# Attention scores of a one-layer vision transformer: query and key split into a rounded part and a remainder, products in fp32r; first two pairs of images packed per image; first layer norm scaled on ScalarE

## The edit

Queries and keys are laid out as two groups of four heads, each head on 32 rows of TensorE, its 16 rows twice. ScalarE rounds the upper 16 rows of a query to fp32r (`q_sub`), and VectorE takes that from the query, so that `q_hl` has the rounded query in 16 rows and the remainder in 16 more; the key's rounded part (`k_hi`) stands in both, and its remainder goes through VectorE (`k_raw`) and GpSimd (`k_lo`). All score products are then fp32r. `SA` uses `q_hl` and `k_hi`. `ST` adds to that a second product of `k_lo` with `q_max`, which also holds the negated maxima, so the old product with `pick` is gone. The projections of queries and keys are made twice, once per group of heads. The first layer norm of the pairs from the second on moves from GpSimd (subtract, multiply) to ScalarE (`x * rstd + offset`). The first two pairs are packed per image into three shares, two of which a DMA on ScalarE's queue brings under the first, so they use the 126-row contraction in 5 steps; `wfirst` and its two loads are gone, and `wtok` is loaded first on ScalarE's queue. The lists of all engines are written anew; the lists are left out below.

```diff
-        q = [sb(f"q{p}", [128, 2, E2, W]) for p in range(NQ)]
-        k = [sb(f"k{p}", [128, 2, W]) for p in range(NQ)]
+        q_sub = sb("q_sub", [128, G, 2, W], F32R)
+        q_hl = [sb(f"q_hl{p}", [128, 2, G, W], F32R) for p in range(NQ)]
+        k_hi = [sb(f"k_hi{p}", [128, 2, G, W], F32R) for p in range(NQ)]
+        k_raw = sb("k_raw", [128, G, 2, W])
+        k_lo = [sb(f"k_lo{p}", [128, 2, G, W], F32R) for p in range(NQ)]
+        q_max = [sb(f"q_max{p}", [128, G, W], F32R) for p in range(2)]
...
-            return (halves(packed[n][rows, s, 0:blocks(s), :])[:, :, :, 0:HALF], by_shift(raw_of(n)[rows, :], s))
+            dst = packed[n][rows, s, 0:blocks(s), :] if s else patches[n][m][0:ROWS, 0:blocks(s), :]
+            return halves(dst)[:, :, :, 0:HALF], by_shift(raw_of(n)[rows, :], s)
...
+            def offset_tokens(n):
+                pool.wait_ge(rstd_ready[0], ln_nth(n, None))
+                upto(pool, x_tok_ready[0], ln_before(0, n))
+                nc.gpsimd.tensor_tensor(offset[:, :], neg_mean[:, :], rstd[0][:, :], ALU.mult).then_inc(offset_ready, 1)
...
+            def keep_k_lo(n, g, m=None):
+                at = columns(m, 1)
+                pool.wait_ge(k_raw_ready, qk_nth(n, g, m))
+                upto(pool, score_t_done, 8 * (n - NQ + 1))
+                nc.gpsimd.tensor_scalar(k_lo[n % NQ][:, at, g, :], k_raw[:, g, at, :], mask_lo, max_row[g],
+                                        ALU.mult, ALU.add).then_inc(k_lo_ready, 1)
...
-                for s in range(1, 2 + m):
-                    dst, src = share(s, n, m)
-                    nc.scalar.activation(dst, src, ACT.Copy).then_inc(packed_act, 1)
+                dst, src = share(2, n, m)
+                nc.scalar.activation(dst, src, ACT.Copy).then_inc(packed_act, 1)
+
+            def hop_first(n, m):
+                if n == 0 and m == 0:
+                    act.wait_ge(blank_set, 1)
+                for s, done, count in ((2, packed_act, 2 * n + m + 1), (1, packed_dve, 3 * n + m + 1)):
+                    act.wait_ge(done, count)
+                    act.dma_start(patches[n][m][ROWS * s:ROWS * (s + 1), 0:blocks(s), :],
+                                  packed[n][BASE * m:BASE * m + ROWS, s, 0:blocks(s), :]
+                                  ).then_inc(first_hopped[n][m], 16)
+
+            def normalise(i, n):
+                act.wait_ge(offset_ready, n)
+                upto(act, xhat_done[i], ln_before(i, n))
+                for c in range(4):
+                    last = nc.scalar.activation(x_tok[i][:, c, :], h_tok[n % NH][:, c * D:(c + 1) * D], ACT.Identity,
+                                                bias=offset[:, c:c + 1], scale=rstd[i][:, c:c + 1])
+                last.then_inc(x_tok_ready[i], 1)
...
-            def keep_q(n, m=None):
-                act.wait_ge(q_done, ln_nth(n, m))
+            def keep_q_sub(n, g, m=None):
+                at = columns(m, 1)
+                act.wait_ge(q_done, qk_nth(n, g, m))
+                if n == 0:
+                    act.wait_ge(consts_in, 16)
+                upto(act, q_hl_ready, qk_count(n) + g - 1 if n else 0)
+                nc.scalar.activation(q_sub[:, g, at, :],
+                                     q_bank(n, m)[:, columns(m, W)].rearrange("p (m t) -> p m t", t=W),
+                                     ACT.Identity, bias=qb_hi[g], scale=mask_hi).then_inc(q_sub_ready, 1)
+
+            def keep_k_hi(n, g, m=None):
+                act.wait_ge(k_done, qk_nth(n, g, m))
                 if n == 0:
                     act.wait_ge(consts_in, 16)
                 upto(act, score_t_done, 8 * (n - NQ + 1))
-                for e, (mask, bias) in enumerate(((mask0, qb0), (mask1, qb1))):
-                    last = nc.scalar.activation(q[n % NQ][:, columns(m, 1), e, :],
-                                                q_bank(n, m)[:, columns(m, W)].rearrange("p (m t) -> p m t", t=W),
-                                                ACT.Identity, bias=bias, scale=mask)
-                last.then_inc(q_ready, 1)
-
-            def keep_k(n, m=None):
-                act.wait_ge(k_done, ln_nth(n, m))
-                if n == 0:
-                    act.wait_ge(consts_in, 16)
-                upto(act, score_t_done, 8 * (n - NQ + 1))
-                nc.scalar.activation(k[n % NQ][:, columns(m, 1), :],
+                nc.scalar.activation(k_hi[n % NQ][:, columns(m, 1), g, :],
                                      k_bank(n, m)[:, columns(m, W)].rearrange("p (m t) -> p m t", t=W),
-                                     ACT.Identity, bias=kb).then_inc(k_ready, 1)
+                                     ACT.Identity, bias=kb[g]).then_inc(k_hi_ready, 1)
...
-            def keep_neg_max(i):
-                act.wait_ge(max_t_done, i + 1)
-                upto(act, score_t_done, 4 * (i - 1))
-                nc.scalar.activation(neg_max[i % 2][:, :], PV[:, 0:W], ACT.Copy).then_inc(neg_max_ready, 1)
...
             def pack_share(n, m):
                 dve.wait_ge(first_in[n][m], 16 * C)
-                dst, src = share(0, n, m)
-                nc.vector.tensor_copy(dst, src).then_inc(packed_dve, 1)
+                if m == 1:
+                    dve.wait_ge(blank_set, 1)
+                for s in (1, 0)[0:m + 1]:
+                    dst, src = share(s, n, m)
+                    nc.vector.tensor_copy(dst, src).then_inc(packed_dve, 1)
...
+                if i == 0 and n > 0:
+                    upto(dve, offset_ready, n - 1)
+                    nc.vector.tensor_scalar(neg_mean[:, :], moments[i][:, :, 0], -1.0, None, ALU.mult)
...
+            def keep_q_hl(n, g, m=None):
+                at = columns(m, 1)
+                dve.wait_ge(q_sub_ready, qk_nth(n, g, m))
+                upto(dve, score_t_done, 8 * (n - NQ + 1))
+                nc.vector.scalar_tensor_tensor(
+                    out=q_hl[n % NQ][:, at, g, :],
+                    in0=q_bank(n, m)[:, columns(m, W)].rearrange("p (m t) -> p m t", t=W),
+                    scalar=qb[g], in1=q_sub[:, g, at, :].bitcast(F32), op0=ALU.add, op1=ALU.subtract)\
+                    .then_inc(q_hl_ready, 1)
+
+            def keep_k_raw(n, g, m=None):
+                at = columns(m, 1)
+                dve.wait_ge(k_hi_ready, qk_nth(n, g, m))
+                upto(dve, k_lo_ready, qk_count(n) + g - 1 if n else 0)
+                nc.vector.scalar_tensor_tensor(
+                    out=k_raw[:, g, at, :],
+                    in0=k_bank(n, m)[:, columns(m, W)].rearrange("p (m t) -> p m t", t=W),
+                    scalar=kb[g], in1=k_hi[n % NQ][:, at, g, :].bitcast(F32), op0=ALU.add, op1=ALU.subtract)\
+                    .then_inc(k_raw_ready, 1)
+
+            def add_max(i):
+                n, m = divmod(i, 2)
+                dve.wait_ge(max_t_done, i + 1)
+                upto(dve, score_t_done, 4 * (i - 1))
+                nc.vector.scalar_tensor_tensor(
+                    out=q_max[i % 2][:, :, :], in0=q_hl[n % NQ][:, m, :, :].bitcast(F32), scalar=mask_lo,
+                    in1=PV[:, 0:W].unsqueeze(1).to_broadcast([128, G, W]), op0=ALU.mult, op1=ALU.add)\
+                    .then_inc(q_max_ready, 1)
+
...
             def embed_image(n, m):
...
                 if n == 0 and m == 0:
+                    pe.wait_ge(wtok_in, 16)
+                    pe.wait_ge(k_raw_ready, 2)
+                if m == 0:
+                    pe.wait_ge(packed_pool, n + 1)
+                else:
+                    pe.wait_ge(packed_dve, 3 * n + 3)
+                pe.wait_ge(first_hopped[n][m], 32)
+                embed_tile(n, m, 0)
+                last = embed_tile(n, m, 1)
+                if n == 0 or m == 1:
+                    last.then_inc(tok_done, 1)
...
-            def project_q(n, m=None):
+            def project_q(n, g, m=None):
                 at = columns(m, W)
                 pe.wait_ge(xhat_ready, ln_nth(n, m))
                 if n == 0:
                     pe.wait_ge(qkv_in, 16)
-                mm(q_bank(n, m)[:, at], wq_sb, xhat[:, at], start=True, stop=True).then_inc(q_done, 1)
-
-            def project_k(n, m=None):
+                    upto(pe, q_hl_ready, qk_nth(n, g, m) - 1 if g else 0)
+                elif g:
+                    pe.wait_ge(k_raw_ready, qk_nth(n, 0, m))
+                mm(q_bank(n, m)[:, at], wq_sb[g], xhat[:, at], start=True, stop=True).then_inc(q_done, 1)
+
+            def project_k(n, g, m=None):
                 at = columns(m, W)
                 pe.wait_ge(xhat_ready, ln_nth(n, m))
                 if n == 0:
                     pe.wait_ge(qkv_in, 16)
+                    upto(pe, k_raw_ready, qk_nth(n, g, m) - 1 if g else 0)
                 else:
-                    pe.wait_ge(q_ready, ln_nth(n, m))
-                mm(k_bank(n, m)[:, at], wk_sb, xhat[:, at], start=True, stop=True).then_inc(k_done, 1)
+                    pe.wait_ge(q_hl_ready, qk_nth(n, g, m))
```

(143 more changed lines are left out.)

303 lines of the change are left out of this document (143 added, 160 removed).

## The computation

```python
B, C, H, N_P, HID = (.., 3, 196, 14, 128)      # patches of 14 x 14, 196 of them, and a class token
tokens = einsum('bsd,hd->bsh', patches, W) + b
h = concatenate([cls, tokens], axis=1) + pos               # 197 tokens of 128
# attention, 8 heads of 16, on layernorm(h)
Q = einsum('bnd,hdk->bhnk', latent, q_proj) + q_bias[None, :, None, :]
K = einsum('bnd,hdk->bhnk', latent, k_proj) + k_bias[None, :, None, :]
V = einsum('bnd,hdk->bhnk', latent, v_proj) + v_bias[None, :, None, :]
S = einsum('bhqk,bhmk->bhqm', Q, K) / D_K ** 0.5
P = softmax(S, axis=-1)
out = einsum('bhqm,bhmk->bhqk', P, V)
h = h + concat_heads(out) @ out_w.T
h = h + (gelu(layernorm(h) @ tril(W1).T + b1) @ tril(W2).T + b2)
```

## Where the time went without the edit

| | before |
|---|---|
| time, median of 3 runs (lowest, highest) | 288.34 us (286.75, 289.25) |
| profiled execution: its time, span of its slowest core | 289.4 us, 287.6 us |
| busy: TensorE matmul, weight loads | 258.8 us (90%), 200.4 us (70%) |
| busy: VectorE, ScalarE, GpSimd | 134.1 us (47%), 123.8 us (43%), 105.5 us (37%) |
| chain that ended last | TensorE 58%, issue 22%, GpSimd 8%, DMA 4%, VectorE 4%, ScalarE 3% |
| stretch 20 to 40 us: TensorE busy, granted clock, DMA share | 17.47 us, 0.50, 0.95 |
| stretch 60 to 80 us: the same | 17.74 us, 0.59, 0.00 |
| stretch 160 to 180 us: the same | 20.00 us, 1.00, 0.18 |

### Its profile

How to read it: one execution, slowest core, us unless ns; L and a number is a source line. 1 busy time by engine, 2 the same in 40 slices (tenths; PEclk the granted TensorE clock), 3 DMA queues, 4 the chain that set the end, 5 groups by cost and what they waited for, 6 DMA issues and landing times.

```text
span 287.6 us, 5959 instructions; the slowest of 8 cores (283.0 to 287.6 us)
## 1 busy us (share of the span) xinstructions
PE 258.8 (90%) x2456; PEld 200.4 (70%) x2456; DVE 134.1 (47%) x294; ACT 123.8 (43%) x189; POOL 105.5 (37%) x110
## 2 busy tenths in 40 slices
PE   7696989999696897998999999999999999899873
PEld 3296969898543685876687787778868857667551
DVE  4304540001585445564436545745645574746053
ACT  2240035000232524535534648634557576468541
POOL 0200200000792007859906765700750543612530
PEclk9955555555755999998899999999999999999888
DMA  6999942800049980491784004200000100002002
GB/s 98 126 118 118 107 52 45 86 0 0 0 137 111 170 106 1 135 116 30 165 93 123 2 2 131 60 2 2 0 2 1 48 13 0 2 2 57 2 0 56
DMA packets 16446, 16.67 MB, mean 58 GB/s; under 512 B 1554, under 2 KB 14570, under 8 KB 16420
## 3 DMA queue, kind: packets, MB, share of 16 engines
q1 hardware_dynamic: 16308, 15.70, 34.4%
q10 hardware_dynamic: 112, 0.60, 1.2%
HBM read 9.03 MB, written 1.61 MB: 37 GB/s over the span
## 4 chain that ended last, share of the span: by engine, by line
PE 58%; issue 22%; POOL 8%; DMA 4%; DVE 4%; ACT 3%; POOLq 0%; SPq 0%; DVEq 0%; ACTq 0%
PE ST L686 9%; PE EMB L616 8%; PE PV L746 8%; PE ST L693 5%; PE ST L600 4%; PE EMB L600 4%; DMA first_raw<-in_x 4%; POOL packed L279 4%; PE SA L678 3%; POOL x_tok L294 3%; PE FFN L777 3%; PE PV L757 2%; PE QKV L654 2%; ACT probs L380 2%; PE QKV L648 1%
## 5 line engine op out<-in xcount | busy, mean ns | idle before, releaser
L483 DVE TENSOR_REDUCE row_max<-SA 100x4 fp32r<-100x792 f32 x64 | 62.9, 982 | 78.4 <-PE SA L678 78.0
L380 ACT ACTIVATE probs<-ST 100x800 f32<-100x800 f32 x62 | 51.9, 837 | 61.7 <-PE ST L693 61.1
L678 PE MATMUL SA<-k,q 32*100 32x198 f32 x512 | 63.6, 369 | 5.0 <-DVE row_max L483 5.0
L686 PE MATMUL ST<-q,k 32*100 32x400 f32 x248 | 59.7, 558 | 5.1 <-ACT probs L380 2.8
L285 POOL TENSOR_TENSOR rstd<-var,neg_half 100x4 f32<-100x4 f32 (+1 forms) x18 | 17.3, 960 | 127.1 <-DVE var L465 127.1
L678 PEld LDWEIGHTS SA<-k,q 32*100 32x100 f32 x512 | 40.6, 172 | 8.0 <-DVE row_max L483 5.4
L294 POOL TENSOR_SCALAR x_tok<-h_tok,moments,rstd 100x128 f32<-100x128 f32 x56 | 43.7, 794 | 1.5
L693 PE MATMUL ST<-neg_max,pick 32*100 32x200 f32 x248 | 42.0, 415 | 0.0
L600 PE MATMUL EMB<-wfirst_sb,packed 42*100 42x128 f32 x168 | 35.4, 407 | 3.2 <-DVE packed L440 3.2
L600 PEld LDWEIGHTS EMB<-wfirst_sb,packed 42*100 42x100 f32 x168 | 34.4, 275 | 4.8 <-issue 4.8
L279 POOL COPY packed<-raw 84x980 f32<-84x980 f32 (+1 forms) x18 | 30.9, 1759 | 0.0
(11 more groups left out here) (102 smaller groups left out, 301.3 us busy)
## 6 DMA issues: line engine op xcount, KB each, us to landing
raw<-in_x SPq DMA_DIRECT2D x42, 150.1 KB
patches<-packed SPq DMA_DIRECT2D x24, 164.1 KB
patches<-packed SPq DMA_DIRECT2D x12, 131.2 KB
out<-out_sb SPq DMA_DIRECT2D x14, 98.0 KB
first_raw<-in_x SPq DMA_DIRECT2D x6, 150.1 KB
wfirst_sb<-in_wfirst ACTq DMA_DIRECT2D x2, 294.0 KB
wtok_sb<-in_wtok SPq DMA_DIRECT2D x1, 315.0 KB
ffn_sb<-in_ffn_weights SPq DMA_DIRECT2D x1, 256.0 KB, 16.9
```

The source lines that it names most:

```text
L380: nc.scalar.activation(probs[i % 2][:, kt, 2 * half:2 * half + 2, :], score_t_banks(unit)[0:T, :, 0:E2 * W], ACT.Exp, scale=DK ** -0.5)\
L483: nc.vector.reduce_max(row_max[i % 2][:, qt, 64 * half:64 * half + 64].rearrange("p (b c) -> p b c", b=2)[:, :, 0:E2], SA[0:T, :, 0:E2 * W ...
L678: return mm(SA[0:T, b, e * W:e * W + KT], q[n % NQ][r, m, e, qt * T:(qt + 1) * T], k[n % NQ][r, m, 0:KT], start=True, stop=True)
L686: return mm(score_t_banks(4 * i + s)[0:T, b, 0:E2 * W], k[n % NQ][r, m, kt * T:(kt + 1) * T], q[n % NQ][r, m, :, :], start=True, stop=False)
```

## Measured

The kernel now needs 13.3% less time.

The kernel after takes 249.54 us (median of 3 runs, 248.91 to 251.18) against 288.34 us before: a ratio of 0.867, 95% interval 0.858 to 0.876, so 38.8 us less.

The account below looks back on a forecast made before the run. The prediction took TensorE to bound the kernel. Its terms were 288.3 - 23 (head) - 22 (units) + 13 (doubled projections) + 5 (waits) = 261 us, stated as 259 us because units may gain more, range 243 to 274.

Parts of the forecast that it names:

- TensorE bounds the kernel, and taking its work away shortens it: Whole kernel: TensorE busy the whole 20 us from 160 to 180 us; the change removes work in two places, adds some in a third.
- The head, 31 us of work less and 8 us given back, net 23: Before the first interleaved unit: 20 instructions per image, not 56; hops and the longer query and key chain give back 8 us.
- A unit goes from 1.10 to 0.75 us: Interleaved score units: 12 one-pass instructions in place of 16, 0.35 us less, 62 times, 22 us.
- 67 ns per matmul with its weight load: Pace from the product with V, 14.5/216; 12 of those are 0.8 us, put at 0.75 us with some shorter ones.
- The doubled projections cost 13 us: Query and key projections: two more per pair, two instructions each at 0.45 us; 1.8 us per pair over seven pairs.
- Scaling on ScalarE and the rounding are off the path: Scaling moved to ScalarE and rounding on three engines: claimed off the path by busy time.
- 5 us on waits: A pair's four projections share one bank and wait for ScalarE and VectorE; 5 us that other work doesn't fill.
- could have held TensorE up for 36 us: Strongest opposing case: TensorE idles about 1.3 us per eviction over seven pairs; with no head gain, near 300 us; slower 0.07.

## Afterwards

### Why the prediction was right, and where a step missed

The forecast was 259 us in a range of 243 to 274, faster; measured were 249.5 us. The main cause of the gain is TensorE's work in the first 80 us. With only the new packing of the first two pairs, and the order of the head that goes with it, put into the kernel before, it took 262.0 us instead of 288.9 us: 26.9 of the 38.8 us. The other 10 to 12 us are the score products in fp32r, net of what their layout costs. The direction and the mechanism were right; the sizes of the gain in the head and in a unit were both too small, so the forecast came out about 10 us too high.

In what follows a unit is the piece of TensorE's work in which score products of two images run interleaved on different rows; a hop is the DMA that brings a share of the packed pixels under the first.

- **TensorE bounds the kernel, and taking its work away shortens it: held, but less so in the kernel after.** With the score products of the kernel after in fp32, and the same lists, a unit is 0.99 us longer, and the kernel took 48.7 us more, for 59 units. But cutting the columns of 14 projections, about 10 us of TensorE's time, gave only 3.0 us (4.3 us by the ratios). TensorE was busy 20.00 us of the 20 from 160 us on before, 19.69 us after, and 18.58 us with these cut. It still sets most of the end, but the other engines now stand close behind it.
- **The head, 31 us of work less and 8 us given back, net 23: right in mechanism, 4 us too low.** The embeddings of the first four images took TensorE 47.6 us before (10.88 us for the first, 12.2 to 12.3 us for each of the others) and 15.0 us with the new packing alone, and the first interleaved unit started 23.9 us earlier (25.6 us in the kernel after, 81.45 to 55.84 us), so 8.7 us were given back. TensorE waits for the hops, 11.63 us for the first one in the kernel after. What was left out stands behind the first unit: before, VectorE's masking of the feed-forward weights came between the reductions, one of its instructions took 7.55 us there, up to the end of a run of GpSimd's copies, and the second unit held TensorE for 5.98 us. With the masking moved ahead of the reductions that instruction took 0.28 us and the unit 1.93 us. These 4.05 us are about what the forecast missed. They are read from single executions, and the move of the masking was not run without the packing. The clock adds something: it was 0.50 to 0.71 in each stretch of 8 us from 20 to 96 us before, and 1.00 from 64 us on with the packing alone. The Trainium skill, "TensorE: Matmul & The Clock Gate", section "What's actually happening", says that "the default state is throttled, and activity releases the throttle"; the traces agree in so far as the granted clock came up to 1.00 some microseconds after the interleaved units began: units from 81.45 us and a clock of 1.00 from 96 us before, units from 57.55 us and a clock of 1.00 from 64 us with the packing alone. From 20 to 40 us before, TensorE was busy for 17.47 of the 20 us, and the clock was 0.50.
- **A unit goes from 1.10 to 0.75 us: this size missed; it goes to 0.61 us.** The 0.75 us came from 67 ns per matmul with its weight load, read from the product with V as busy time over count. That group's two forms run into one another, so each one's busy time covers the other's too. On the timeline before, 32 of them start at 211.05 us and the next work at 212.54 us: 47 ns each, and 12 at 47 ns are 0.56 us. The unit measured 0.54 us to the next work. Another account fits as well: the four score products that follow one another on the same rows start 90 ns apart in fp32r, with about 180 ns at either end. The runs don't tell these two apart. In fp32 the unit takes 1.53 us, more than the 1.13 us of its 24 instructions at 47 ns, and one product of 200 columns becomes two instructions of 170 ns each, 3.8 times the 90 ns. The Trainium skill, "FP8 and Floating Point Precision", section "TensorE Precision Notes", says that true fp32 makes four passes through the array, and the trace is close to it. The Trainium skill, "TensorE: Matmul & The Clock Gate", section "Wait — 56ns, not 53.3ns?", gives for back-to-back bf16 matmuls N over 2.4 GHz and about 2.5 ns from start to start once warm; for 200 columns that is an estimate of 86 ns, and the 90 ns of the trace are close to it. From start to next work a unit fell from 1.04 us (209.14 to 210.18) to 0.54 us, so 59 units (the forecast had 62) are 29.5 us and not 22.
- **The doubled projections cost 13 us: right as TensorE's time, too high as time at the end.** A projection instruction kept its 0.45 us (10.9 us for 24). Cutting the second group's to 2 of 400 columns brought the kernel from 249.5 to 246.6 us only.
- **Scaling on ScalarE and the rounding are off the path: right for the scaling.** With the scaling back on GpSimd the kernel took 249.9 us. The rounding was not taken out.
- **5 us on waits: near, as far as the sum shows it.** With 29.5 us in place of 22 us the forecast's own sum gives 29.5 - 13 - 5 = 11.5 us for the score part, and 10 to 12 us were measured. The four evictions of a pair, by which ScalarE and VectorE take the projections out of the one bank they share and which could have held TensorE up for 36 us, did not: from 56 us on it waited 0.2 us for a key's remainder and not once for a query; the largest wait is 3.9 us in all, for the exponentials. What is given back shows elsewhere: of the 58 us by which fp32r shortens the units, 48.7 us reach the end. In the kernel after, the clock was 0.79 from 64 to 88 us and again from 200 to 216 us, where the packing alone held 1.00 in both. At 206 to 208 us TensorE was busy for 0.75 of 2 us while it waited for the exponential and for the scaled tokens, and the clock was 0.50 in the six microseconds behind it.

In sum: 4 to 5 us missed in the head, 6 to 8 us in the score part (forecast 22 - 13 - 5 = 4 us, measured 10 to 12). Both forecasts were too cautious, the first mostly by a stall that the new order of the head removed, the second mostly by a pace misread from overlapping groups.

### What to carry to other kernels

A rule for reading: take the pace of pipelined matmuls from the starts on the timeline (start of the run of them to start of the next work, over their number); a group's busy time over its count is too high where two forms of one line overlap. A layout that looks like a loss (score units 1.53 us in fp32 against 1.04 us before, twice the projections: 298.3 us in all, against 288.9 us before) can pay when it is what lets every product go in one pass (0.54 us): judge the two together. And once TensorE has idle gaps, price further cuts of its work at less than their length: 10 us of columns taken away gave 3 us. And where an experiment moves an order along with the thing under test, look for what the order alone did: here a single VectorE instruction, 7.55 us in one place and 0.28 us in another, stood for about 4 us.

### What the runs showed that I had not expected

- The clock stayed at half speed in a busy head. With the 42-row products TensorE was busy 17.47 of 20 us from 20 us on at a clock of 0.50; with the packing alone, the stretch of 64 to 88 us, by then with interleaved units, went at 1.00 with TensorE busy 21.27 of 24 us, and before, the stretch of 96 to 120 us with the same kind of work went at 1.00 too, busy 21.29 of 24 us. Whether rows, density or order of the matmuls made the difference was not tried apart.
- The kernel with the longer units held its clock better: in the four executions with fp32 score products the median core had 0.947 to 0.958, in the three of the kernel after 0.887 to 0.900. A mean of 0.95 between the two levels is a tenth of the span at 1.2 GHz, so over spans of about 292 and 244 us that is an estimate of 25 to 31 us at 1.2 GHz against 49 to 55 us. It could account for the ten microseconds that the shorter units don't bring to the end; no run shows that it does.
- A VectorE instruction of 128x128 values took 5.7 to 7.5 us on the eight cores of the kernel before, and 0.28 us in the kernel after. On each of the eight it ended 0.14 to 0.16 us after the end of a run of six copies on GpSimd, whether it had started 2.8 or 4.7 us behind that run's start. That GpSimd held it up is read from these ends; it was not tried apart.
